# A language-model tower, one core: the expert stage's input scaled in its transposed form, with a weight row spread by DMA

## The chip, the cores and the metric

One NeuronCore of a Trainium2 chip runs the whole program. The metric is the device time of one execution in microseconds (us). Five engines work side by side, each through its own program in order: TensorE (PE, matrix products into PSUM), VectorE (DVE), ScalarE (ACT), GpSimd (POOL), and SyncE (SP), which here only issues DMAs and waits. They meet through counting semaphores.

## The reference, cut to what matters

Eight sequences of 512 tokens of width 128 go through a token-attention block, four layers of linear attention with a feed-forward, and last a stage of eight experts. Only the last one is touched:

```python
def _L0_ffn_ref(x, Wg, W1, b1, W2, b2):
    logits = jnp.einsum('btd,de->bte', x, Wg)
    probs = jax.nn.softmax(logits, axis=-1)
    top_p, _top_i = jax.lax.top_k(probs, K)
    top_p = top_p / jnp.sum(top_p, axis=-1, keepdims=True)
    b2_sum = jnp.sum(b2, axis=0)
    out = jnp.zeros_like(x)
    for i in range(K):
        w_in = x * top_p[..., i:i + 1]
        h = jax.nn.gelu(jnp.einsum('btd,edf->ebtf', w_in, W1) + b1[:, None, None, :], approximate=False)
        out = out + jnp.einsum('ebtf,efd->btd', h, W2) + b2_sum
    return out
```

K is 2 and there are 8 experts with 512 hidden columns each. Every expert sees every token, once weighted by the first gate weight and once by the second.

## The kernel before, in words

**The stage.** In the expert stage `experts(b)` treats one sequence b after another, eight in all; each engine has its own `experts`, and sequences 1 to 6 run as a loop. Inside, u counts 32 blocks of 128 hidden columns (8 experts, 4 blocks each). For one u, PE forms x·W1 of the first weighted input in three passes (L1549 to L1551: the input and the weight are split into a rounded part `hi` and a rest `lo`) three blocks ahead (`lead`); DVE multiplies that block by the ratio of the second gate weight to the first (`second`, L1018); ACT takes the gelu of both (L1249, L1250); DVE adds them into `hid` (L1037); PE multiplies `hid` by W2 (L1586). For the 16 blocks in `SPLIT`, `hid` is itself split into `hid_hi` and `hid_lo`, mostly by POOL (L587, L590), for five of them with the rounding on ACT (L1243), and PE multiplies them in three passes (L1564 to L1566) three blocks later (`SPLIT_LAG`).

**The gate of the next sequence.** While sequence b runs, the gate of b + 1 is worked out in small steps at fixed blocks u. The tables `AT` (for PE, ACT and DVE) and `GATE_AT` (for POOL) name the block behind whose work a step is written, and since each engine runs its program in order, that is the step's place on the engine. Ahead of u = 0 POOL adds the two inputs (`gate_sum`, L548); later DVE takes statistics, POOL normalises into `gx`, PE transposes `gx`, ACT copies it out as `gT` (the tile nrm1), PE forms the logits, and DVE takes the two largest (`gate_top`, u = 15). Then POOL works out `ratio` and `gden` (`gate_ratio`, behind the split of u = 15; L566, L567), and DVE the first gate weight `p1`, one column per 128 tokens (`gate_share`, u = 18, L861). POOL multiplies `gx` by `p1`, token on the partition (`gate_input`, behind the split of u = 18, L571); PE transposes the product (`input_transposes`, u = 21, helper line L263) into the PSUM bank `GTB`; ACT rounds it out as `x1_hi` (`input_hi`, u = 24, L1229), and DVE takes the rest `x1_lo` (`input_lo`, u = 26, L1012). PE waits for both (`x1_ready`) ahead of the first block of sequence b + 1, in its turn u = 29.

**The queue of SP.** `ratio_row` takes the ratio from a column per token to a row that lies on all partitions: when `gden` is ready, one DMA writes the 512 numbers to DRAM with their order turned (L307), SP waits for its landing, and a second DMA spreads that row over 128 partitions into `rb` (L312), and SP waits again. Then comes the store of the finished sequence (L317). Both happen once per gate, seven times in all (sequences 1 to 7; the gate of sequence 0 goes another way, ahead of the stage).

Of the kernel before, what the change touches and what calls it, by code (L numbers as in the profile page):

```python
# [7 lines left out]
P = 128  # L8
B = 8
S = 512  # L10
T = S // P
# [21 lines left out]

AT = dict(result_T=3, result=6, stats=2, gate_T=8, transposed=11, logits=12, top=15, share=18, input_T=21,
          input_hi=24, input_lo=26)
GATE_AT = dict(norm=1, ratio=15, input=18)

# [28 lines left out]
def build(nc, ids, emb, pos, consts, tok_w, tok_rows, attn_w, attn_bo, ffn_w, moe_up, moe_dn, moe_down, moe_c, out):  # L68
# [7 lines left out]
    with ctx:  # L76
# [92 lines left out]
        ratio = sb("ratio", [P, T])  # L169
        gden = sb("gden", [P, T])  # L170
        p1 = sb("p1", [P, T])

        gx, xs, gT = n[0], nrm[0], nrm[1][:, :, :].rearrange("p t d -> p (t d)")
        HB = [i % RING for i in range(len(SPLIT))]
        z2 = [hT[i] for i in range(2)]
# [3 lines left out]
        hid = [kT[0], kT[1], qT[0], qT[1]]  # L179

        ratio_rows = nc.dram_tensor("ratio_rows", (S,), F32, kind="Internal").ap()
        ps = ctx.enter_context(nc.psum_tensor("ps", [P, 8, 512], F32))

        def bank(i):
# [85 lines left out]
        def _(sp):  # L270
# [33 lines left out]
            def ratio_row(b, first=False):  # L304

                sp.wait_ge(gden_ready, b + 1)
                sp.dma_start(ratio_rows.rearrange("(t p) -> p t", p=P), ratio[:, :],  # L307
                             allow_slow_non_contiguous=True).then_inc(rb_row, 16)
                sp.wait_ge(rb_row, b * 16)
                if not first:  # L310
                    sp.wait_ge(mz2_ready, (b - 1) * (E * J))
                sp.dma_start(rb[:, turn(b)], ratio_rows.partition_broadcast(P)).then_inc(rb_ready, 16)  # L312
                sp.wait_ge(rb_ready, b * 16)

            def store(b):
                sp.wait_ge(out_ready, b + 1)
# [13 lines left out]
        def _(pool):  # L330
# [230 lines left out]
            def gate_ratio(stp, b, later=True):  # L561

                pool.wait_ge(gap_ready, b + 1)
                if later:
                    pool.wait_ge(rb_row, (b - 1) * 16)
                stp.done(pool.tensor_tensor(ratio[:, :], e_t[:, :], gap[:, :], ALU.pow))  # L566
                pool.tensor_tensor(gden[:, :], ratio[:, :], one_t[:, :], ALU.add).then_inc(gden_ready, 1)  # L567

            def gate_input(b):
                pool.wait_ge(p1_ready, b + 1)  # L570
# [22 lines left out]
            def experts(b, first=False, last=False):  # L593

                if not last:
                    stp = gate_steps(b + 1)
                    gate_sum(b + 1)
                for i, u in enumerate(SPLIT):
                    split_hidden(b, i, i >= RING or not first)
                    if not last:  # L600
                        if u == GATE_AT["norm"]:
                            gate_norm(stp, b + 1)
                        if u == GATE_AT["ratio"]:
                            gate_ratio(stp, b + 1, not first)
# [23 lines left out]
        def _(dve):  # L628
# [378 lines left out]
                layer_phases(layer)  # L1007
            layer_phases(LAYERS - 1, last=True)

            def input_lo(b):  # L1010
                dve.wait_ge(x1_hi_ready, b + 1)
                dve.tensor_tensor(x1_lo[:, turn(b)], bank(GTB), x1_hi[:, turn(b)].bitcast(F32),  # L1012
                                  ALU.subtract).then_inc(x1_ready, 1)

            def second(b, u):
# [9 lines left out]
            def experts(b, first=False, last=False):  # L1025
                for u in range(E * J):
                    if u + 1 < E * J:
                        second(b, u + 1)
                    elif not last:
                        dve.wait_ge(rb_ready, (b + 1) * 16)  # L1030
                        second(b + 1, 0)
                    if not first and u < 4 or u >= 4:
                        free = (u - 4) % (E * J)
                        if free in SPLIT:
                            dve.wait_ge(hid_split, (b if u >= 4 else b - 1) * len(SPLIT) + (SPLIT.index(free) + 1))
                    dve.wait_ge(mg_ready, b * (E * J) + (u + 1))
                    dve.tensor_tensor(hid[u % 4][:, :], bank(MZB[u % 4]), g2[u % 2][:, :], ALU.add).then_inc(mh_ready, 1)  # L1037
                    if u == AT["result"] and not first:
                        result(b - 1)
                    if not last:  # L1040
                        if u == AT["stats"]:
                            gate_stats(b + 1)
                        if u == AT["top"]:
                            gate_top(b + 1)
                        if u == AT["share"]:
                            gate_share(b + 1)
                        if u == AT["input_lo"]:
                            input_lo(b + 1)

            gate_share(0)  # L1050
            input_lo(0)
            dve.wait_ge(rb_first, 1)
            second(0, 0)
            experts(0, first=True)
# [7 lines left out]
        def _(act):  # L1062
# [161 lines left out]
            layer_phases(LAYERS - 1, last=True)  # L1224


            def input_hi(b):
                act.wait_ge(xs_ps, b + 1)
                act.activation(x1_hi[:, turn(b)], bank(GTB), ACT.Copy).then_inc(x1_hi_ready, 1)  # L1229

            def ratios(b):
                act.activation(rb[:, turn(b)], bank(GLB), ACT.Copy).then_inc(rb_first, 1)
# [12 lines left out]
            def experts(b, first=False, last=False):  # L1245
                for u in range(E * J):
                    act.wait_ge(mz2_ready, b * (E * J) + (u + 1))
                    b1 = c_moe[:, E + u:E + u + 1]
                    act.activation(bank(MZB[u % 4]), bank(MZB[u % 4]), ACT.Gelu, bias=b1)  # L1249
                    act.activation(g2[u % 2][:, :], z2[u % 2][:, :], ACT.Gelu, bias=b1).then_inc(mg_ready, 1)  # L1250
                    if u - 1 in ACT_HI:
                        round_hidden(b, u - 1, first)
                    if u == 1 and not first:
                        out_bias(b - 1)
                    if not last:
                        if u == AT["transposed"]:
# [5 lines left out]
            input_hi(0)  # L1262
            ratios(0)
            experts(0, first=True)
            with act.Fori(1, B - 1) as b:
# [6 lines left out]
        def _(pe):  # L1272
# [259 lines left out]
                layer_phases(layer)  # L1532
            layer_phases(LAYERS - 1, last=True)

            def input_transposes(b, first=False):

                pe.wait_ge(xs_ready, b + 1)
                ins = transposes(pe, GTB, lambda t: xs[:, t, :])
                if first:
                    for t in range(T):  # L1540
                        ins = pe.matmul(bank(GLB)[:, t * P:(t + 1) * P], ratio[:, t:t + 1].broadcast_to([P, P]), ident,
                                        start=True, stop=True)
                ins.then_inc(xs_ps, 1)

            def up(b, u):
# [23 lines left out]
            def experts(b, first=False, last=False):  # L1569
                for u in range(E * J):  # L1570
# [28 lines left out]
            input_transposes(0, True)  # L1599
# [78 lines left out]
```

## Time and profile before

| | before |
|---|---|
| median of 3 runs | 1120.31 us (1119.34 to 1120.66) |
| the profiled execution's own time | 1120.73 us |
| its span in the profile | 1118.8 us |
| PE busy over the span | 1042.7 us (93%) |
| DVE, ACT, POOL busy | 818.7, 731.4, 690.9 us |
| DMA issues of `ratio_rows` / `rb` | 7 / 7 |

The span runs from the first to the last instruction; the 1.9 us that the execution's own time has more lie around it. The expert stage takes the span from about 708 us to its end. Busy times of matmuls are pipelined with modelled ends, so a high share of PE is read together with the idle time in front of its instructions.

### The profile page before, as it was taken

The page shows a single profiled execution, that of the slowest core. Times are in us where ns is not written, and L with a number is a line of the kernel's source. Part 1 is how long each engine was busy: PE and PEld are TensorE (multiplying, and loading weights), DVE is VectorE, ACT ScalarE, POOL GpSimd, SP SyncE. Part 2 cuts the span into 40 slices and gives each one's busy share as a digit, 9 for nine tenths or more (in the row PEclk, how much of TensorE's full clock was granted, in tenths as well). Part 3 has the DMA queues.
Part 4 walks back from the last instruction along what each step waited for, and adds up shares of the span by engine and source line. Part 5 has one row for each costly group of instructions (what it writes and reads, how often), then busy time and mean ns, then how long its engine had stood idle before and what let it go on. Part 6 is the DMA issues. An engine that isn't in the chain of part 4 may idle for free.

```text
span 1118.8 us, 19548 instructions
## 1 busy us (share of the span) xinstructions
PE 1042.7 (93%) x5384; PEld 753.6 (67%) x5384; DVE 818.7 (73%) x2356; ACT 731.4 (65%) x1313; POOL 690.9 (62%) x1000
## 2 busy tenths in 40 slices
PE   5999888698999899898999899799999999999998
PEld 3766655586668766786668766576766667676765
DVE  2777888776656765677557753688888888888886
ACT  2333455465566655665566545598888888898887
POOL 7633367886328752677238631486868687786956
PEclk9999999799999999999999999999999999999999
DMA  5100000000000010000000000000000000000000
GB/s 164 38 1 0 1 0 19 1 0 13 29 20 1 0 41 1 19 0 12 28 19 1 1 1 0 1 11 10 11 9 9 9 9 9 19 9 9 9 10 10
DMA packets 14028, 15.55 MB, mean 14 GB/s; under 512 B 5152, under 2 KB 10144, under 8 KB 13856
## 3 DMA queue, kind: packets, MB, share of 16 engines
q1 hardware_dynamic: 12960, 12.93, 4.0%
q0 software_dynamic: 1024, 2.10, 0.7%
q8 instruction: 19, 0.31, 0.1%
q14 instruction: 25, 0.20, 0.1%
HBM read 12.91 MB, written 2.11 MB: 13 GB/s over the span
## 4 chain that ended last, share of the span: by engine, by line
PE 56%; issue 14%; POOL 13%; DVE 11%; ACT 4%; POOLq 1%; DMA 0%; DVEq 0%; ACTq 0%
PE ps L1586 8%; PE ps L1362 6%; PE ps L263 5%; PE ps L1549 4%; PE ps L1550 4%; PE ps L1551 4%; POOL cm L478 4%; PE ps L1414 3%; POOL rstd L340 2%; PE ps L1564 2%; PE ps L1566 2%; PE ps L1565 2%; PE ps L1447 2%; PE ps L1332 2%; PE ps L1457 2%
## 5 line engine op out<-in xcount | busy, mean ns | idle before, releaser
L1249 ACT ACTIVATE ps<-ps,c_moe 128x512 f32<-128x512 f32 x256 | 168.6, 659 | 45.4 <-DVE hT L1018 44.8
L1018 DVE TENSOR_TENSOR hT<-ps,rb 128x512 f32<-128x512 f32 x256 | 174.5, 682 | 13.7 <-PE ps L1551 13.0
L1250 ACT ACTIVATE pr<-hT,c_moe 128x512 f32<-128x512 f32 x256 | 183.5, 717 | 0.0
L1362 PE MATMUL ps<-g,w_f 128*128 128x512 f32 x320 | 164.0, 594 | 0.0
L1549 PE MATMUL ps<-x_hi,w_up_hi 128*128 (+1 forms) x256 | 148.6, 581 | 3.0 <-issue 1.6
L1127 ACT ACTIVATE g<-ps,w_f 128x512 f32<-128x512 f32 x160 | 108.4, 688 | 64.8 <-PE ps L1334 64.6
L338 POOL TENSOR_TENSOR st_nmean<-st_mv,minus_t 128x4 f32<-128x4 f32 x80 | 16.0, 200 | 173.4 <-DVE st_mv L645 173.4
L478 POOL TENSOR_TENSOR cm<-cm 128x136 f32<-128x136 f32 x192 | 90.7, 473 | 49.1 <-DVE cm L883 36.6
L1332 PE MATMUL ps<-x_hi,w_hi 128*128 128x512 f32 x160 | 102.5, 641 | 9.0 <-DVE x_lo L664 9.0
L1037 DVE TENSOR_TENSOR qT<-ps,pr 128x512 f32<-128x512 f32 x128 | 88.1, 688 | 20.0 <-ACT pr L1250 17.5
L1037 DVE TENSOR_TENSOR kT<-ps,pr 128x512 f32<-128x512 f32 x128 | 88.0, 687 | 19.5 <-ACT pr L1250 16.5
L1551 PE MATMUL ps<-x_hi,w_up_lo 128*128 (+1 forms) x256 | 100.9, 394 | 0.0
L1550 PE MATMUL ps<-x_lo,w_up_hi 128*128 (+1 forms) x256 | 100.8, 394 | 0.0
L830 DVE TENSOR_TENSOR x<-ps,x 128x512 f32 (+1 forms) x64 | 44.1, 689 | 76.7 <-PE ps L263 52.2
L590 POOL TENSOR_TENSOR hid_lo<-qT,hid_hi 128x512 fp32r<-128x512 f32 x72 | 93.0, 1291 | 4.7
L587 POOL TENSOR_TENSOR hid_hi<-qT,one_t 128x512 fp32r<-128x512 f32 x56 | 58.3, 1042 | 46.5 <-DVE qT L1037 46.5
L1586 PE MATMUL ps<-kT,w_down 128*128 128x512 f32 x144 | 74.3, 597 | 1.9 <-ACT yT L1236 1.0
L590 POOL TENSOR_TENSOR hid_lo<-kT,hid_hi 128x512 fp32r<-128x512 f32 x56 | 72.4, 1294 | 2.8
L1549 PEld LDWEIGHTS ps<-x_hi,w_up_hi 128*128 128x128 f32 x256 | 48.2, 188 | 38.1 <-issue 32.6
L263 PEld LDWEIGHTS ps<-con,n 128*128 128x128 f32 x352 | 42.9, 144 | 44.9 <-issue 39.0
L1085 ACT ACTIVATE hT<-ps,w_f 128x512 f32<-128x512 f32 x40 | 30.6, 776 | 64.4 <-PE ps L263 64.4
L1550 PEld LDWEIGHTS ps<-x_lo,w_up_hi 128*128 128x128 f32 x256 | 48.4, 189 | 31.6 <-issue 26.6
(156 smaller groups left out, 2618.2 us busy)
## 6 DMA issues: line engine op xcount, KB each, us to landing
w_f<-ffn_w SPq DMA_DIRECT2D x5, 515.5 KB, 3.3
w_up<-moe_up SPq DMA_DIRECT2D x4, 512.0 KB, 4.0
out<-h_tok SPq DMA_DIRECT2D x8, 256.0 KB, 2.3
rb<-ratio_rows SPq DMA_DIRECT2D x7, 256.0 KB, 5.0
w_la<-attn_w SPq DMA_DIRECT2D x4, 257.0 KB, 3.3
w_dn<-moe_dn SPq DMA_DIRECT2D x4, 256.0 KB, 4.2
w_down<-moe_down SPq DMA_DIRECT2D x1, 1024.0 KB, 10.1
x<-emb,idx POOLq DMA_INDIRECT x32, 2.5
```

The costliest lines, as they stand in the source:

```text
L478: ins = pool.tensor_tensor(cm[s][:, u, 0:CW], cm[s][:, u - 1, 0:CW], cm[s][:, u, 0:CW], ALU.add)
L590: pool.tensor_tensor(hid_lo[HB[i]][:, :], src, hid_hi[HB[i]][:, :].bitcast(F32), ALU.subtract).then_inc(hid_split, 1)
L1018: dve.tensor_tensor(z2[u % 2][:, :], bank(MZB[u % 4]), rb[:, turn(b)], ALU.mult).then_inc(mz2_ready, 1)
L1037: dve.tensor_tensor(hid[u % 4][:, :], bank(MZB[u % 4]), g2[u % 2][:, :], ALU.add).then_inc(mh_ready, 1)
L1249: act.activation(bank(MZB[u % 4]), bank(MZB[u % 4]), ACT.Gelu, bias=b1)
L1250: act.activation(g2[u % 2][:, :], z2[u % 2][:, :], ACT.Gelu, bias=b1).then_inc(mg_ready, 1)
L1332: pe.matmul(dst, w1_hi[:, w], h_hi[s], start=True, stop=False)
L1362: ins = pe.matmul(bank(YB[s]), w_f[:, FF + j * P:FF + (j + 1) * P], g[u % 4][:, :], start=(j == 0), stop=(j == J - 1))
L1549: pe.matmul(dst, w_up_hi[:, w], x1_hi[:, turn(b)], start=True, stop=False)
L1550: pe.matmul(dst, w_up_hi[:, w], x1_lo[:, turn(b)], start=False, stop=False)
L1551: pe.matmul(dst, w_up_lo[:, w], x1_hi[:, turn(b)], start=False, stop=True).then_inc(mz_ps, 1)
L1586: ins = pe.matmul(bank(MYB), w_down[:, w:w + P], hid[u % 4][:, :], start=(u == 0), stop=(u == E * J - 1))
```

## The change

The gate weight no longer scales `gx` ahead of a second transposition. Instead `p1` takes the way that the ratio takes: a DMA writes it to DRAM as a row (`p1_rows`), another spreads it over the partitions into the new tile `p1b`. POOL multiplies `gT`, the already transposed x of the logits, by `p1b` into `xT` (the tile nrm0), and ACT and DVE read `xT` from SBUF where they read the PSUM bank. POOL's step is written behind the split of u = 22 where it was behind that of u = 18; the steps of ACT and DVE stay at u = 24 and 26. Both DMAs are issued by SP behind those of the ratio and wait with the same two semaphores, whose counts now rise by 32 per gate. Sequence 0 keeps the old way.

```diff
-AT = dict(... share=18, input_T=21,
+AT = dict(... share=18,
-GATE_AT = dict(norm=1, ratio=15, input=18)
+GATE_AT = dict(norm=1, ratio=15, input=22)
...
+        p1b = sb("p1b", [P, S])
+        xT = nrm[0][:, :, :].rearrange("p t d -> p (t d)")
...
-                sp.wait_ge(rb_row, b * 16)
+                sp.wait_ge(rb_row, b * 32 - 16)
                 if not first:
                     sp.wait_ge(mz2_ready, (b - 1) * (E * J))
                 sp.dma_start(rb[:, turn(b)], ratio_rows.partition_broadcast(P)).then_inc(rb_ready, 16)
-                sp.wait_ge(rb_ready, b * 16)
+                sp.wait_ge(rb_ready, b * 32 - 16)
+
+                sp.wait_ge(p1_ready, b + 1)
+                sp.dma_start(p1_rows.rearrange("(t p) -> p t", p=P), p1[:, :],
+                             allow_slow_non_contiguous=True).then_inc(rb_row, 16)
+                sp.wait_ge(rb_row, b * 32)
+                sp.wait_ge(xs_ready, b)
+                sp.dma_start(p1b[:, :], p1_rows.partition_broadcast(P)).then_inc(rb_ready, 16)
+                sp.wait_ge(rb_ready, b * 32)
...
+            def gate_input_T(b):
+                pool.wait_ge(rb_ready, b * 32)
+                pool.wait_ge(gl_ps, b + 1)
+                pool.tensor_tensor(xT, gT, p1b[:, :], ALU.mult).then_inc(xs_ready, 1)
...
-                            gate_input(b + 1)
+                            gate_input_T(b + 1)
...
-                        dve.wait_ge(rb_ready, (b + 1) * 16)
+                        dve.wait_ge(rb_ready, (b + 1) * 32 - 16)
...
-                            input_hi(b + 1)
+                            input_hi(b + 1, xs_ready, xT)
...
-                        if u == AT["input_T"]:
-                            input_transposes(b + 1)
```

On SP's queue, from the last weight load to the second sequence of the stage, before:

```order
L302 DMA w_f<-ffn_w 128x1031 [waits yT_ready_1]
L307 DMA ratio_rows<-ratio 128x4x1 [waits gden_ready]
L312 DMA rb<-ratio_rows 128x512 [waits rb_row]
L317 DMA out<-h_tok 128x4x128 [waits out_ready,rb_ready]
L307 DMA ratio_rows<-ratio 128x4x1 [waits gden_ready]
L312 DMA rb<-ratio_rows 128x512 [waits mz2_ready,rb_row]
```

and with the change:

```order
L305 DMA w_f<-ffn_w 128x1031 [waits yT_ready_1]
L310 DMA ratio_rows<-ratio 128x4x1 [waits gden_ready]
L315 DMA rb<-ratio_rows 128x512 [waits rb_row]
L319 DMA p1_rows<-p1 128x4x1 [waits p1_ready,rb_ready]
L323 DMA p1b<-p1_rows 128x512 [waits xs_ready,rb_row]
L328 DMA out<-h_tok 128x4x128 [waits out_ready,rb_ready]
```

The write of `p1` stands behind the landing of `rb`, and the store of a finished sequence behind the landing of `p1b`.

On POOL, in the loop over sequences, from the split of u = 18 (in tile qT0) on, before:

```order
L587 TENSOR_TENSOR hid_hi3<-qT0,one_t 128x512 [waits mh_ready]
L589 REGISTER_ALU
L590 TENSOR_TENSOR hid_lo3<-qT0,hid_hi3 128x512 [waits hid_hi_ready]
L571 TENSOR_TENSOR nrm0<-n0,p1 128x512 [waits p1_ready]
L581 REGISTER_ALU
L583 REGISTER_ALU [waits hid_used]
L590 TENSOR_TENSOR hid_lo0<-qT1,hid_hi0 128x512 [waits act_hi_ready]
```

and with the change, from the split of u = 22 (in tile qT0 again) on:

```order
L603 TENSOR_TENSOR hid_hi2<-qT0,one_t 128x512 [waits mh_ready]
L605 REGISTER_ALU
L606 TENSOR_TENSOR hid_lo2<-qT0,hid_hi2 128x512 [waits hid_hi_ready]
L581 REGISTER_ALU
L583 TENSOR_TENSOR nrm0<-nrm1,p1b 128x512 [waits gl_ps,rb_ready]
L597 REGISTER_ALU
L602 REGISTER_ALU [waits hid_used]
L603 TENSOR_TENSOR hid_hi3<-qT1,one_t 128x512 [waits mh_ready]
```

The multiplication moved from between the splits of u = 18 and 19 to between those of u = 22 and 23, and it waits for a DMA (`rb_ready`) where it waited for DVE (`p1_ready`).

On ACT, in the same loop, around the rounding of the next input at u = 24, with the change (before, the same rows stood there, with the PSUM tile ps in place of nrm0 and a wait on PE's `xs_ps`):

```order
L1265 ACTIVATE ps<-ps,c_moe 128x512 [waits mz2_ready]
L1266 ACTIVATE pr10<-hT0,c_moe 128x512
L1245 ISA [waits xs_ready]
L1245 ACTIVATE x1_hi<-nrm0 128x512
L1263 REGISTER_ALU
L1265 ACTIVATE ps<-ps,c_moe 128x512 [waits mz2_ready]
L1266 ACTIVATE pr11<-hT1,c_moe 128x512
```

The place is the same; the rounding now waits for POOL's multiplication, and the gelus of u = 25 stand behind it.

## Rows read from the trace of the kernel before

**Rows 1.** The page: busy time by engine, share of the span.

```profile
PE 1042.7 (93%) x5384; PEld 753.6 (67%) x5384; DVE 818.7 (73%) x2356; ACT 731.4 (65%) x1313; POOL 690.9 (62%) x1000
```

**Rows 2.** Busy us by engine in 50 us; then granted clock, DMA share, GB/s.

```profile
core 0: us, PE busy (x) PEld busy (x) DVE busy (x) ACT busy (x) POOL busy (x), PEclk, DMA share, GB/s
900.00:950.00 50.00, 49.51 (x195) 34.32 (x194) 43.38 (x83) 43.14 (x72) 38.05 (x38) 1.00 0.04 11
```

**Rows 3.** Chain that ended last, 880 to 935: shares; one piece (start, us, what).

```profile
by line: PE ps L1586 23.9%; PE ps L1549 13.1%; PE ps L1551 11.8%; PE ps L1550 11.8%; PE ps L1566 6.8%; PE ps L1564 6.8%; PE ps L1565 6.8%; issue 3.4%; PE ps L1349 2.9%; ACT pr L1250 2.5%; PE ps L263 2.4%; DVE hT L1018 2.3%; DVE st L840 1.4%
897.57 0.44 PE ps L263 x4
```

**Rows 4.** Timeline (start us, us, ...) of SP's queue: first, fourth, last of seven pairs.

```profile
738.52 0.39 SPq L307 DMA_DIRECT2D ratio_rows<-ratio  x1
747.50 0.33 SPq L312 DMA_DIRECT2D rb<-ratio_rows  x1
890.74 0.36 SPq L307 DMA_DIRECT2D ratio_rows<-ratio  x1
901.03 0.33 SPq L312 DMA_DIRECT2D rb<-ratio_rows  x1
1042.88 0.36 SPq L307 DMA_DIRECT2D ratio_rows<-ratio  x1
1053.41 0.33 SPq L312 DMA_DIRECT2D rb<-ratio_rows  x1
```

**Rows 5.** DMA issues: those three broadcasts, and the stores; KB each, us to landing.

```profile
rb<-ratio_rows SPq DMA_DIRECT2D x1, 256.0 KB, 5.2
rb<-ratio_rows SPq DMA_DIRECT2D x1, 256.0 KB, 3.4
rb<-ratio_rows SPq DMA_DIRECT2D x1, 256.0 KB, 3.5
out<-h_tok SPq DMA_DIRECT2D x8, 256.0 KB, 2.3
```

**Rows 6.** Timeline of POOL around the fourth gate.

```profile
890.52 0.20 POOL L567 TENSOR_TENSOR gden<-ratio,one_t 128x4 f32<-128x4 f32 x1
894.48 1.05 POOL L571 TENSOR_TENSOR nrm<-n,p 128x512 f32<-128x512 f32 x1
900.22 1.29 POOL L590 TENSOR_TENSOR hid_lo<-qT,hid_hi 128x512 fp32r<-128x512 f32 x1
901.48 1.03 POOL L587 TENSOR_TENSOR hid_hi<-qT,one_t 128x512 fp32r<-128x512 f32 x1
```

**Rows 7.** Timeline of ACT: the rounding, and the gelus of u = 25.

```profile
899.66 0.59 ACT L1229 ACTIVATE x_hi<-ps 128x512 f32 x1
900.14 0.66 ACT L1249 ACTIVATE ps<-ps,c_moe 128x512 f32<-128x512 f32 x1
900.71 0.72 ACT L1250 ACTIVATE pr<-hT,c_moe 128x512 f32<-128x512 f32 x1
```

**Rows 8.** Timeline of DVE: the gate weight, and the sum of u = 25.

```profile
891.94 0.17 DVE L861 RECIPROCAL p<-gden 128x4 f32<-128x4 f32 x1
901.54 0.69 DVE L1037 TENSOR_TENSOR kT<-ps,pr 128x512 f32<-128x512 f32 x1 [0.45 <-POOL hid_lo L590]
```

**Rows 9.** Timeline of PE: the W2 product of u = 25.

```profile
902.74 1.02 PE L1586 MATMUL ps<-kT,w_down 128*128 128x512 f32 x2
```

**Rows 10.** PE in single us of an earlier stage: busy, granted clock, DMA, GB/s.

```profile
264.00:265.00 1.00, 0.00 (x0) 1.00 0.00 0
266.00:267.00 1.00, 1.00 (x7) 0.78 0.09 25
267.00:268.00 1.00, 1.00 (x6) 0.50 0.00 0
269.00:270.00 1.00, 1.00 (x5) 0.51 0.00 0
270.00:271.00 1.00, 1.00 (x9) 1.00 0.00 0
```

More of the change, by code:

```diff
@@ L31 @@
 POOL_STEPS = dict(ta=4, tf_0=2, tf_1=12, la_front=10, la_back=4, lf=2, mg=4)
-AT = dict(result_T=3, result=6, stats=2, gate_T=8, transposed=11, logits=12, top=15, share=18, input_T=21,
+AT = dict(result_T=3, result=6, stats=2, gate_T=8, transposed=11, logits=12, top=15, share=18,
           input_hi=24, input_lo=26)
-GATE_AT = dict(norm=1, ratio=15, input=18)
+GATE_AT = dict(norm=1, ratio=15, input=22)
 SPLIT = [1, 7, 9, 10, 12, 13, 15, 18, 19, 21, 22, 23, 24, 26, 27, 28]
@@ L181, in build @@
         ratio_rows = nc.dram_tensor("ratio_rows", (S,), F32, kind="Internal").ap()
+        p1_rows = nc.dram_tensor("p1_rows", (S,), F32, kind="Internal").ap()
         ps = ctx.enter_context(nc.psum_tensor("ps", [P, 8, 512], F32))
@@ L564, in gate_ratio @@
                 if later:
-                    pool.wait_ge(rb_row, (b - 1) * 16)
+                    pool.wait_ge(rb_row, (b - 1) * 32)
                 stp.done(pool.tensor_tensor(ratio[:, :], e_t[:, :], gap[:, :], ALU.pow))
                 pool.tensor_tensor(gden[:, :], ratio[:, :], one_t[:, :], ALU.add).then_inc(gden_ready, 1)
+            def gate_input_T(b):
+                pool.wait_ge(rb_ready, b * 32)
+                pool.wait_ge(gl_ps, b + 1)
+                pool.tensor_tensor(xT, gT, p1b[:, :], ALU.mult).then_inc(xs_ready, 1)
             def gate_input(b):
@@ L1008, in _, with input_lo @@
             layer_phases(LAYERS - 1, last=True)
-            def input_lo(b):
+            def input_lo(b, src):
                 dve.wait_ge(x1_hi_ready, b + 1)
-                dve.tensor_tensor(x1_lo[:, turn(b)], bank(GTB), x1_hi[:, turn(b)].bitcast(F32),
+                dve.tensor_tensor(x1_lo[:, turn(b)], src, x1_hi[:, turn(b)].bitcast(F32),
                                   ALU.subtract).then_inc(x1_ready, 1)
@@ L1047, in experts @@
                         if u == AT["input_lo"]:
-                            input_lo(b + 1)
+                            input_lo(b + 1, xT)
             gate_share(0)
-            input_lo(0)
+            input_lo(0, bank(GTB))
             dve.wait_ge(rb_first, 1)
@@ L1224, in _, with input_hi @@
             layer_phases(LAYERS - 1, last=True)
-            def input_hi(b):
-                act.wait_ge(xs_ps, b + 1)
-                act.activation(x1_hi[:, turn(b)], bank(GTB), ACT.Copy).then_inc(x1_hi_ready, 1)
+            def input_hi(b, ready, src):
+                act.wait_ge(ready, b + 1)
+                act.activation(x1_hi[:, turn(b)], src, ACT.Copy).then_inc(x1_hi_ready, 1)
             def ratios(b):
@@ L1258, in experts @@
                         if u == AT["input_hi"]:
-                            input_hi(b + 1)
+                            input_hi(b + 1, xs_ready, xT)
             act.wait_ge(setup_dve, 2)
-            input_hi(0)
+            input_hi(0, xs_ps, bank(GTB))
             ratios(0)
@@ L1533, in _, with first_input @@
             layer_phases(LAYERS - 1, last=True)
[L1535 to L1542, printed above, removed]
+            def first_input():
+                pe.wait_ge(xs_ready, 1)
+                transposes(pe, GTB, lambda t: xs[:, t, :])
+                for t in range(T):
+                    ins = pe.matmul(bank(GLB)[:, t * P:(t + 1) * P], ratio[:, t:t + 1].broadcast_to([P, P]), ident,
+                                    start=True, stop=True)
                 ins.then_inc(xs_ps, 1)
@@ L1594, in experts @@
                             logits(b + 1)
-                        if u == AT["input_T"]:
-                            input_transposes(b + 1)
                 ins.then_inc(my_ps, 1)
-            input_transposes(0, True)
+            first_input()
             pe.wait_ge(d_down, 16)
```

## The prediction

> **What bounds the kernel now.** I read the page first: PE is the busiest engine, 1042.7 us or 93% of the span, DVE next with 73% [rows 1]. The change lies in the expert stage alone, so I asked for busy time by stretches of 50 us there: PE is busy 49.51 of 50 us, DVE 43.38, ACT 43.14, POOL 38.05, at the full granted clock of 1.00 (2.4 GHz) [rows 2]. The chain that ended last says the same of 880 to 935 us: the six lines of expert products (L1586, L1549 to L1551, L1564 to L1566) hold most of it, and ACT and DVE appear with 2 to 3% each [rows 3]. So in this stage a microsecond in which PE waits is a microsecond of the kernel: no other bound lies far below it in which the loss could hide, and no slack of PE can win it back.
>
> The next view is the timeline of each engine around the gate of one sequence, the fourth. Its clock starts at 890.74, when SP issues the write of the ratio, right after POOL's `gden` (890.52 + 0.20) [rows 4, 6]. I count from there ("+"). DVE has `p1` at 892.11, +1.4 [rows 8]. POOL scales x at 894.48, +3.7 [rows 6]; ACT rounds the transposed product at 899.66, +8.9, and goes on to the gelus of u = 25 at 900.14 and 900.71 [rows 7]; DVE adds that block at 901.54 [rows 8], and PE multiplies it at 902.74, +12.0 [rows 9].
>
> The last view is SP's queue. The write of 512 numbers as single elements is slow to return: between its issue and that of the broadcast, which waits for it, lie 8.98, 10.29 and 10.53 us in the first, fourth and last gate [rows 4]. The broadcasts land 5.2, 3.4 and 3.5 us after their issue [rows 5]. The two together take 14.2, 13.7 and 14.0 us: a slow write is followed by a fast broadcast. The pair costs 14.0 us. Before, that was hidden: `rb` is needed only at the end of the sequence.
>
> **The change part by part.**
>
> *Removed on PE:* four transposes per gate, one piece of 0.44 us on the chain [rows 3], seven times 3.1 us. That would be the gain, since PE is the bound. *Removed on POOL:* one multiplication of 1.05 us [rows 6].
>
> *Added on POOL:* the same multiplication with two full operands. The nearest row is `hid_lo`, also two full operands, 1.29 us [rows 6]; the old one had 1.05, which is the lower bound. *ACT and DVE* read `xT` from SBUF where they read PSUM; the rows of the trace with a 128x512 tile take 0.59 to 0.72 us on ACT [rows 7] and 0.69 on DVE [rows 8] whatever they read, so I count nothing, with 0.1 us either way.
>
> *Added on SP:* the same pair again, of the same shapes, and behind the first. SP waits for `rb` to land, then issues the write of `p1`, waits, issues the broadcast, waits. `p1` itself has long been ready at +1.4 and does not matter. With 14.0 us for each pair, `p1b` lands at +28.0. Bounds: 13.7 and 14.2 per pair, so +27.4 to +28.4.
>
> For the write I weigh a rule against the trace. The rows say 9 to 10.5 us until the waiting instruction is released [rows 4]. The Trainium skill, DMA: Bandwidth & Descriptors, section Anatomy of one DMA, gives a DMA a fixed cost of about 2.0 us plus its bytes over the bandwidth. By that each write would take about 2 us and `p1b` would land near +11 with the fast broadcasts of the trace; it is a rule fitted on another path, the rows are of this very instruction, and I go by the rows.
>
> *What waits for it.* POOL stands at its multiplication behind the split of u = 22, which ended at 901.51 [rows 6], +10.8, or 1.05 us earlier without the old one ahead of it; it stands there until +28.0, and the splits of u = 23 on are queued behind. ACT stands at its rounding, u = 24, from +8.9 on, with all later gelus behind it. DVE then waits for the gelus of u = 25, and PE, which has gone through the first product of u = 28 and the split product of u = 22, waits for `hid` of u = 25. So the whole stage stops, and it stops once per gate.
>
> *Restart.* POOL multiplies from +28.0 to +29.3. With 0.1 us of handing over (ACT ends at 901.43, DVE starts at 901.54 [rows 7, 8]) ACT begins its rounding at +29.4. The gelus of u = 25 end 1.77 us later (899.66 to 901.43 [rows 7]), at +31.2; DVE's sum takes 0.1 + 0.69, to +32.0; PE goes on at +32.1. Before, it was there at +12.0 [rows 9]. The delay is **20.1 us**. The transposes saved lie ahead of this wait and only make it longer: their gain is zero, its cover being the stall itself. From PE's return to the next `gden` the work is what it was, and PE sets its pace.
>
> *The clock.* After some 20 us of idling PE will be found at the lower level. In an earlier stage PE was idle in the microsecond from 264, and the granted clock then read 0.78, 0.50 and 0.51 in the rows from 266, 267 and 269 while PE was fully busy, and 1.00 again from 270 [rows 10]: some 3.4 us at 1.2 GHz, in which half of the work is lost, **1.7 us** per gate. Bounds: 0.8 and 2.5 us, half as much and half again.
>
> *The sum.* (20.1 + 1.7) x 7 gates = 152.6 us. Made against the profiled execution's 1120.73 us that is 1273.3; it stands 0.4 us above the median of the runs, 1120.31, so the forecast is **1273 us**. The gate of sequence 0 is untouched, and nothing after the last gate changes.
>
> *The bounds of this case.* Low: pairs of 13.7 (0.6 less), a clock loss of 0.8, and 0.5 us won because ACT, DVE and POOL come out of the stop with less behind them: 19.8 x 7, 1259 us. High: pairs of 14.2 (0.4 more), 2.5 us of clock, and 0.5 us of extra waits: 23.5 x 7, 1285 us.
>
> **The rivals.**
>
> *A slow restart.* POOL leaves the stop with the splits of u = 23 on still ahead of it; if PE must wait for them once more, each gate costs one split more, 1.03 + 1.29 = 2.3 us [rows 6], and PE, idle again, may stay at 1.2 GHz for longer. 2.3 x 7 = 16 us: 1289. For it speaks that POOL runs from 900.22 into 901.48 without a gap [rows 6]. Against it: POOL's split of u = 23 needs until about +31.7, before PE is back at all.
>
> *A short second pair.* The second write may return as fast as the stores of the output do, 2.3 us [rows 5], and the broadcast in 3.4: 5.7 in place of 14.0, 8.3 x 7 = 58 us less, 1215. Against it: all three writes shown of the same shape needed 9 us or more. The skill's fixed cost, cited above, would point this way.
>
> *Hidden, and a little faster.* The other side: `p1b` lands before ACT comes to its rounding, so nobody waits, and PE keeps the saved 0.44 us per gate: 1120.3 - 3.1 = 1117 us. It decides at +7.5 (8.9 less the multiplication and the handing over). The fastest two pairs that the rows allow make +27.4, and no row of a first pair is near 7.5. That the transposes are not removed after all is excluded, since the order of PE has none there.
>
> **How the numbers follow.** The forecast's case gets 0.82, the slow restart 0.13, the short second pair 0.04, hidden 0.01. The range of 1253 to 1293 us holds the first with its bounds and most of the second; the other two stay outside with 0.05. A change within 0.2% (2.2 us), about what a measurement of this kernel can tell from none, would need a delay that just eats the gain; no case gives that, and I leave it 0.005. Faster by more: the hidden case, 0.01. Slower: 0.985.
>
> **What would show it.** In the changed profile: SP's four issues of one gate at 0, +9 to +10.5, +14 and +23 to +24.5, and POOL's multiplication at +28; ACT's rounding at about +29.4 with an idle time of 20 us before it that ends with POOL; PE idle for some 20 us once per gate, seven times, and the granted clock at 0.5 for a few microseconds after; the gates 72 us apart where they were 50.7 (738.52 to 1042.88, six steps [rows 4]). Wrong would be: a second write that returns at once, a PE idle time clearly shorter than ACT's, a second wait of PE on POOL behind the first, or a clock that stays up.

## The result, and the profile after

The changed kernel takes 1267.8 us (median of 4 runs, 1266.76 to 1268.75), the kernel before 1119.82 us beside it (4 runs). The ratio is 1.1318, with a 95% interval of 1.13 to 1.1336: slower by 148.0 us, where 152.6 were forecast. The profiled execution took 1268.75 us, its span is 1266.9.

The page of the changed kernel, first the busy times that answer to [rows 1]:

```profile
PE 1054.0 (83%) x5356; PEld 759.0 (60%) x5356; DVE 820.0 (65%) x2356; ACT 734.7 (58%) x1313; POOL 697.3 (55%) x1000
```

No engine has more work than 12 us above before; all of their shares fell. The time is idle time, and the list of waits of the expert stage (engine and line, whom it waited for: us in total, times, the longest) says whose:

```profile
engine line waited for: us in total, times, longest us
DVE kT L1053 <- ACT pr L1266: 155.9, 45, 21.0
...
ACT x_hi L1245 <- POOL nrm L583: 138.6, 7, 20.4
PE ps L1601 <- DVE kT L1053: 138.5, 7, 20.3
POOL nrm L583 <- DMA p1b<-p_rows: 117.8, 7, 17.3
```

Read from below: seven times POOL waits for the landing of `p1b`, ACT for POOL's product, DVE for ACT's gelu, PE for DVE's sum. PE loses 138.5 us, 19.8 per gate. POOL's own wait for the DMA is shorter, 117.8 us. That difference looks like bookkeeping here; the first experiment shows that it is not.

The timeline of SP's queue, for the first, the fourth and the last gate, answers to [rows 4]:

```profile
738.48 0.39 SPq L310 DMA_DIRECT2D ratio_rows<-ratio  x1
...
954.53 0.36 SPq L310 DMA_DIRECT2D ratio_rows<-ratio  x1
963.17 0.33 SPq L315 DMA_DIRECT2D rb<-ratio_rows  x1
968.27 0.36 SPq L319 DMA_DIRECT2D p_rows<-p  x1
976.72 0.33 SPq L323 DMA_DIRECT2D p1b<-p_rows  x1
...
1169.80 0.36 SPq L310 DMA_DIRECT2D ratio_rows<-ratio  x1
```

The gates stand 71.9 us apart (six steps from 738.48 to 1169.80) where they were 50.7. Counted from 954.53, the fourth gate's issues lie at +8.64, +13.74 and +22.19. The rest of that gate is in the timeline of the other engines (start, us; in brackets the idle time before and who ended it), and answers to [rows 6 to 9]:

```profile
981.99 1.26 POOL L583 TENSOR_TENSOR nrm<-nrm,p1b 128x512 f32<-128x512 f32 x1 [16.88 <-DMA p1b<-p_rows]
...
983.43 0.63 ACT L1245 ACTIVATE x_hi<-nrm 128x512 f32 x1 [19.87 <-POOL nrm L583]
...
985.34 0.69 DVE L1053 TENSOR_TENSOR kT<-ps,pr 128x512 f32<-128x512 f32 x1 [20.46 <-ACT pr L1266]
...
986.09 1.22 PE L1601 MATMUL ps<-kT,w_down 128*128 128x512 f32 x1 [19.83 <-DVE kT L1053]
```

POOL multiplies at +27.5, ACT rounds at +28.9, PE is back at +31.6, where +28.0, +29.4 and +32.1 were forecast. The clock follows in windows (busy us by engine, then the granted clock), as in [rows 10]:

```profile
970.00:980.00 10.00, 0.00 (x0) 0.00 (x0) 0.00 (x0) 0.00 (x0) 0.00 (x0) 0.50 0.02 2
...
988.00:990.00 2.00, 2.00 (x6) 1.61 (x5) 2.00 (x4) 1.16 (x3) 1.92 (x2) 0.50 0.00 0
990.00:991.00 1.00, 1.00 (x5) 0.77 (x4) 0.80 (x2) 1.00 (x3) 1.00 (x2) 0.89 0.00 0
```

From 970 to 980 every engine stands still; PE comes back at 986.1 and runs at half of its clock until some 4 us later.

### The profile page after: what moved, and what is told of

Same layout as the page of the kernel before. It is cut to its first block, busy times and chain, and to the rows that moved or that the text cites. A ratio compares the mean times of both kernels' runs of the same rounds, so it can differ in the third digit from the quotient of the medians.

```text
span 1266.9 us, 19533 instructions
## 1 busy us (share of the span) xinstructions
PE 1054.0 (83%) x5356; PEld 759.0 (60%) x5356; DVE 820.0 (65%) x2356; ACT 734.7 (58%) x1313; POOL 697.3 (55%) x1000
## 4 chain that ended last, share of the span: by engine, by line
issue 35%; PE 29%; POOL 22%; DVE 9%; ACT 3%; POOLq 1%; DMA 0%; DVEq 0%; ACTq 0%
POOL hid_hi L603 6%; PE ps L1378 5%; PE ps L266 4%; POOL cm L489 3%; POOL hid_lo L606 3%; PE ps L1430 3%; POOL rstd L351 2%; PE ps L1601 2%; PE ps L1463 2%; PE ps L1447 2%; PE ps L1348 1%; PE ps L1473 1%; PE ps L1349 1%; PE ps L1350 1%; ACT pr L1266 1%
## 5 line engine op out<-in xcount | busy, mean ns | idle before, releaser
L1601 PE MATMUL ps<-kT,w_down 128*128 128x512 f32 x144 | 81.6, 650 | 140.4 <-DVE kT L1053 139.3
L1564 PE MATMUL ps<-x_hi,w_up_hi 128*128 (+1 forms) x256 | 152.0, 594 | 1.6 <-issue 1.6
L1601 PEld LDWEIGHTS ps<-kT,w_down 128*128 128x128 f32 x144 | 27.3, 200 | 151.9 <-DVE kT L1053 142.8
L603 POOL TENSOR_TENSOR hid_hi<-qT,one_t 128x512 fp32r<-128x512 f32 x56 | 60.9, 1087 | 51.8 <-DVE qT L1053 51.8
L1245 ACT ACTIVATE x_hi<-nrm 128x512 f32 (+1 forms) x7 | 4.4, 630 | 138.6 <-POOL nrm L583 138.6
L583 POOL TENSOR_TENSOR nrm<-nrm,p1b 128x512 f32<-128x512 f32 x7 | 8.8, 1262 | 117.8 <-DMA p1b<-p_rows 117.8
```

The source lines that it names most:

```text
L603: pool.tensor_tensor(hid_hi[HB[i]][:, :], src, one_t[:, 0:1].broadcast_to([P, S]), ALU.mult).then_inc(hid_hi_ready, 1)
L1564: pe.matmul(dst, w_up_hi[:, w], x1_hi[:, turn(b)], start=True, stop=False)
L1601: ins = pe.matmul(bank(MYB), w_down[:, w:w + P], hid[u % 4][:, :], start=(u == 0), stop=(u == E * J - 1))
```

## The experiments

Times are medians; each ratio is to the kernel before, run beside it. The three kernels without a ratio were executed once. no_wait, place18, pool_short and lo_psum leave out the first gate weight of sequences 1 to 7, and grouped_write gives it to other tokens; the rest compute the whole. "Input steps" are POOL's multiplication, ACT's rounding and DVE's rest of the next sequence's input; that rest is the tile `x_lo`.

| run | what it has | us | ratio, 95% interval |
|---|---|---|---|
| no_wait | no wait for the DMA | 1147.09 | 1.0246 (1.0231 to 1.0261) |
| late_input | input steps 2 to 5 blocks later | 1231.4 | one execution |
| both_writes | the two writes together | 1188.6 | one execution |
| grouped_write | second write in runs of four numbers | 1215.03 | one execution |
| warm_pe | PE kept busy in the stop | 1260.3 | 1.1258 (1.1234 to 1.1283) |
| place18 | no wait, POOL's old place | 1123.17 | 1.0022 (1.0013 to 1.0031) |
| pool_short | as place18, multiplication of 1.05 us | 1127.22 | 1.0062 (1.005 to 1.0075) |
| lo_psum | as pool_short, DVE's rest from PSUM | 1120.6 | 1.0006 (0.9997 to 1.0015) |
| early_gate | whole, gate earlier | 1125.9 | 1.0047 (1.0033 to 1.0061) |
| dve_mult | whole, early, DVE multiplies in SBUF | 1128.33 | 1.0079 (1.0067 to 1.0091) |
| dve_psum | whole, early, DVE multiplies in PSUM | 1117.65 | 0.9978 (0.9969 to 0.9987) |
| dve_psum2 | the same, strides exchanged | 1114.92 | 0.9956 (0.9942 to 0.997) |

### What the stop consists of

**no_wait** keeps all four DMAs and POOL's place and takes away what POOL waits for:

```diff
...
-                pool.wait_ge(rb_ready, b * 32)
                 pool.wait_ge(gl_ps, b + 1)
-                pool.tensor_tensor(xT, gT, p1b[:, :], ALU.mult).then_inc(xs_ready, 1)
+                pool.tensor_tensor(xT, gT, p1c[:, :], ALU.mult).then_inc(xs_ready, 1)
```

> Leaves out the gate weight of sequences 1 to 7: POOL multiplies by a tile of ones that is set once at the start, so it waits for no DMA; both DMAs of p1 are still issued, into a tile that nobody reads. Theory (the whole loss is the wait for p1b): the time falls to that of the kernel before less the transposes, 1119.8 - 3.1 = about 1117 us, between 1115 and 1120, and PE never idles 20 us. Rival (the two added DMAs on SP, the multiplication with two full operands or its place between the splits of u = 22 and 23 cost time by themselves): it stays well above 1120, in the extreme near 1268.

It took 1147.09 us: 120.7 us of the loss went, and 27 us stayed. The rival had named POOL's place as one of three possible causes. The timeline in the fourth gate, whose ratio write SP issues at 901.64:

```profile
912.18 1.29 POOL L583 TENSOR_TENSOR nrm<-nrm,p1c 128x512 f32<-128x512 f32 x1
...
913.64 0.63 ACT L1245 ACTIVATE x_hi<-nrm 128x512 f32 x1 [2.98 <-POOL nrm L583]
...
916.30 1.13 PE L1601 MATMUL ps<-kT,w_down 128*128 128x512 f32 x2 [2.94 <-DVE kT L1053]
```

POOL multiplies without any wait (no bracket), at +10.5, because it has the splits up to u = 22 to do first. ACT has stood at its rounding for 2.98 us when it gets the product, and PE loses 2.94, in the seven gates 20.6 us. So behind the wait for the DMA lies a second one, for POOL's place. The DMA had only hidden it: in the changed kernel ACT waits 138.6 - 117.8 = 20.8 us longer than POOL, and in no_wait ACT's wait for POOL is 20.7 us in all.

The clock falls behind this short stop too. PE is back at 916.30 (busy us of PE, then the granted clock):

```profile
916.00:917.00 1.00, 0.70 (x3) 1.00 0.25 2
917.00:918.00 1.00, 1.00 (x4) 0.77 0.00 0
918.00:919.00 1.00, 1.00 (x4) 0.50 0.00 0
...
920.00:921.00 1.00, 1.00 (x4) 0.52 0.00 0
921.00:922.00 1.00, 1.00 (x6) 1.00 0.00 0
```

How much of the 27 us beyond the 20.6 this clock makes was not measured.

**late_input** leaves the DMAs alone and gives them more time: POOL's step behind the split of u = 27, those of ACT and DVE at u = 28.

```diff
-          input_hi=24, input_lo=26)
-GATE_AT = dict(norm=1, ratio=15, input=22)
+          input_hi=28, input_lo=28)
+GATE_AT = dict(norm=1, ratio=15, input=27)
```

> POOL's multiplication stands behind the split of u = 27, ACT's rounding and DVE's rest at u = 28. Theory (each gate loses what p1b is late at the first place that PE needs): p1b still lands at +27.4, and the engines run on to the first block of the next sequence, which PE reaches at about +16.7 in the kernel before. The rest is ready at +27.4 + 1.3 + 0.6 + 0.7 = +30, so PE idles 13 to 14 us per gate in place of 19.6, and the kernel takes 1268 - 7 x 6 = about 1226 us (1215 to 1235). Rival (the loss is a fixed price of the DMA pair, or of the restart, wherever it is awaited): 1268 us.

1231.4 us. PE now waits ahead of sequence b + 1 itself, for DVE's rest:

```profile
PE ps L1564 <- DVE x_lo L1028: 100.8, 7, 15.0
```

14.4 us per gate for 19.8: the steps moved later take their share off, and the DMAs still end too late for the sequence.

**both_writes** issues the write of `p1` right behind that of the ratio, and `p1b` ahead of `rb`:

```diff
                 sp.dma_start(ratio_rows.rearrange("(t p) -> p t", p=P), ratio[:, :],
                              allow_slow_non_contiguous=True).then_inc(rb_row, 16)
+                sp.wait_ge(p1_ready, b + 1)
+                sp.dma_start(p1_rows.rearrange("(t p) -> p t", p=P), p1[:, :],
+                             allow_slow_non_contiguous=True).then_inc(rb_row, 16)
+                sp.wait_ge(rb_row, b * 32)
...
```

> SP issues the write of p1 right behind that of the ratio, waits for both, then issues both broadcasts, p1b first. Theory (the two pairs cost twice because they stand one behind the other): both rows are back at about +10.5 to +12, both broadcasts land at +15 to +17, PE idles 7 to 9 us per gate, 1268 - 7 x 11 = about 1190 us (1175 to 1205). Rival (the two writes share one slow path and add up to 18 us wherever they are issued): p1b at +22 to +24, about 1235 us.

1188.6 us. Its queue, in the fourth gate:

```profile
919.03 0.37 SPq L310 DMA_DIRECT2D ratio_rows<-ratio  x1
920.44 0.36 SPq L313 DMA_DIRECT2D p_rows<-p  x1
928.86 0.33 SPq L317 DMA_DIRECT2D p1b<-p_rows  x1
929.24 0.43 SPq L320 DMA_DIRECT2D rb<-ratio_rows  x1
```

Two slow writes side by side both returned within 9.8 us of the first issue. POOL's semaphore counts both broadcasts, so that POOL still waits for the later one, `rb`. The order that the change gave them, one pair behind the other's landing, cost 1267.8 - 1188.6 = 79 us.

**grouped_write** gives the second write runs of four numbers from each partition. The tokens then stand in another order in the row, which POOL uses as it is.

```diff
-                sp.dma_start(p1_rows.rearrange("(t p) -> p t", p=P), p1[:, :],
-                             allow_slow_non_contiguous=True).then_inc(rb_row, 16)
+                sp.dma_start(p1_rows.rearrange("(p t) -> p t", p=P), p1[:, :]).then_inc(rb_row, 16)
```

> The write of p1 alone puts the four numbers of a partition side by side in DRAM, so the row has its tokens in another order (each token gets the weight of another one). Theory (the write is slow because its 512 elements go out singly): that write returns in 2 to 4 us in place of 8.5, the first one stays slow, p1b lands at +20 to +22, and the kernel takes 1268 - 7 x 6 = about 1226 us (1215 to 1235). Rival (a small write to DRAM is slow by itself, whatever its layout): 1268 us.

1215.03 us, at the lower edge of what was expected. SP's own waits show the two forms of the same 2 KB beside each other:

```profile
SPq L315 <- DMA ratio_rows<-ratio: 60.9, 7, 10.5
...
SPq L322 <- DMA p_rows<-p: 8.9, 7, 2.6
```

8.7 us per write number by number, 1.3 us in runs of four, where 2 to 4 were expected. It is the cutting into single numbers that costs.

**warm_pe** lets PE multiply something useless while it would stand:

```diff
+                    if u == 25 and not last:
+                        for _ in range(80):
+                            pe.matmul(bank(GTB), w_up_hi[:, 0:P], x1_hi[:, turn(b)], start=True, stop=True)
```

> In its turn u = 25, ahead of the wait, PE does 80 products more of 128x128 by 128x512 into a PSUM bank that is free there; nothing reads them. At 0.234 us each they fill 18.7 of the 19.6 us in which PE would idle. Theory (1.4 to 2 us per gate go to the lower clock behind the stop): the granted clock stays at 1.00 and the kernel wins 7 x 1.4 = 10 us, about 1258 us (1252 to 1261). Rival (what is lost beside the idle time is the refilling of the engines, not the clock): 1268 us, with the clock at 1.00.

1260.3 us at a mean clock of 0.989, where the changed kernel had 0.933. The stop is as long as in the changed kernel (ACT waits 138.9 us for POOL where it waited 138.6), but PE leaves it at full speed. So 7.5 us of the 148, or 1.1 per gate, were the clock. At full speed PE also meets a wait behind the stop, 0.5 us per gate, that the changed kernel does not have:

```profile
PE ps L1564 <- DVE kT L1053: 3.7, 7, 0.6
```

### Where the gain of the transposes went

**place18** is no_wait with POOL's multiplication back behind the split of u = 18.

```diff
-GATE_AT = dict(norm=1, ratio=15, input=22)
+GATE_AT = dict(norm=1, ratio=15, input=18)
```

> As the run with the tile of ones (the gate weight of sequences 1 to 7 is left out, the DMAs stay), with POOL's multiplication back behind the split of u = 18. Theory (the 27 us that the first such run lost come from the place behind the split of u = 22, which POOL only reaches at +10.5, when ACT has been at its rounding since +8.6): ACT no longer waits, and what is left is the gain of the transposes, 7 x 0.44 = 3 us: about 1117 us (1115 to 1119). Rival (the 27 us come from the multiplication with two full operands or from the DMAs): about 1147 us.

1123.17 us: POOL's place was 23.9 of the 27 us, and the 1117 expected did not come. Without any wait for the DMA or for POOL's place the kernel is still slower than before, by 0.13 to 0.31%, though PE has the transposes less. That the multiplication now takes 1.29 us instead of 1.05 was the first guess, and **pool_short** removes that, with one column of ones in place of the full tile:

```diff
-                pool.tensor_tensor(xT, gT, p1c[:, :], ALU.mult)
+                pool.tensor_tensor(xT, gT, one_t[:, 0:1].broadcast_to([P, S]), ALU.mult)
```

> As the run with the tile of ones behind the split of u = 18, but POOL multiplies by a broadcast column of ones, an instruction of 1.05 us as in the kernel before, in place of 1.29 (the gate weight of sequences 1 to 7 is left out, the DMAs stay). So against the kernel before only the four transposes per gate are gone and the DMAs added. Theory (from the split of u = 18 on POOL runs without a gap and PE waits for its splits, so what PE saves there is given back): the time of the kernel before within 1 us, ratio 0.999 to 1.001. Rival (PE is the bound and keeps what it saves): 3 us less, ratio 0.997.

Both numbers were missed: with the shorter multiplication the kernel became slower, 1127.22 us. Its timeline at u = 26 shows another thing:

```profile
905.64 1.29 POOL L605 TENSOR_TENSOR hid_lo<-kT,hid_hi 128x512 fp32r<-128x512 f32 x1
...
905.68 1.80 DVE L1027 TENSOR_TENSOR x_lo<-nrm,x_hi 128x512 f32 x1
...
906.89 1.49 POOL L602 TENSOR_TENSOR hid_hi<-qT,one_t 128x512 fp32r<-128x512 f32 x1
...
908.12 0.66 ACT L1264 ACTIVATE ps<-ps,c_moe 128x512 f32<-128x512 f32 x1 [1.96 <-DVE hT L1033]
...
908.73 0.50 PE L1563 MATMUL ps<-x_hi,w_up_hi 128*128 x1 [0.63 <-DVE qT L1052]
```

DVE's rest `x_lo`, 0.68 us in before and in the changed kernel, starts 0.04 us after POOL's split here, takes 1.80 and ends 0.55 us behind that split; POOL's next one takes 1.49 where 1.04 is usual; then ACT and PE wait for DVE. The mean of the rest is 1.77 us here. In place18 it is 0.98, which mixes two cases: 1.81 in the one gate of six where it starts 0.03 us behind a split of POOL, and 0.79 to 0.82 in the other five, where it starts near the end of one split and some 0.2 us ahead of the next, which then takes 1.74 for 1.30. In the changed kernel the order is the other one, DVE first, and there POOL pays:

```profile
987.66 0.68 DVE L1028 TENSOR_TENSOR x_lo<-nrm,x_hi 128x512 f32 x1
...
987.82 1.42 POOL L603 TENSOR_TENSOR hid_hi<-qT,one_t 128x512 fp32r<-128x512 f32 x1 [0.71 <-DVE qT L1053]
```

**lo_psum** tests that with one edit to pool_short: DVE reads the same values from the PSUM bank, where the transposed x still lies.

```diff
-                            input_lo(b + 1, xT)
+                            input_lo(b + 1, bank(GTB))
```

> As pool_short (POOL multiplies by ones behind the split of u = 18, so the first gate weight is not applied from sequence 1 on), with one edit: DVE takes the rest x1_lo from the PSUM bank, which holds the same values, and not from xT in SBUF. Theory (the rest, with both operands in SBUF, and POOL's splits slow each other): the rest takes 0.68 us again where it took 1.80, POOL's splits beside it 1.04 and 1.29, PE's idle time on DVE around u = 27 and 28 goes, and the time falls from 1127.2 to 1117 us (1116 to 1120): before, less 0.44 us of transposes x 7. Rival (where the operands lie is not the cause, PE simply has no 3 us to give): 1124 to 1128.

The rest took 0.68 us in every gate (the group below holds six of the seven; us in total and mean ns behind the bar), and the time fell by 6.6 us to 1120.6:

```profile
L1027 DVE TENSOR_TENSOR x_lo<-ps,x_hi 128x512 f32 x6 | 4.1, 680 | 0.0
```

The collision is shown. The other half of the theory fell: 1117 us was expected, and the kernel with no transposes, no wait and no collision stands level with before. That is the theory on record for pool_short, which that run's collision had covered: what PE saves, it gives back in waits behind POOL's splits. lo_psum's list of waits from 740 to 1044 us has PE waiting where the kernel before has nearly none (there 1.2 and 0.5 us on DVE's kT, and no line on POOL):

```profile
PEld ps L1578 <- POOL hid_lo L605: 2.9, 11, 0.4
...
PE ps L1563 <- DVE kT L1052: 2.6, 6, 0.6
...
PEld ps L1600 <- DVE kT L1052: 1.2, 5, 0.4
PEld ps L1563 <- DVE kT L1052: 0.7, 2, 0.6
```

and its timeline at the blocks behind u = 25 (start, us) shows the place:

```profile
901.26 0.69 DVE L1052 TENSOR_TENSOR kT<-ps,pr 128x512 f32<-128x512 f32 x1 [0.49 <-POOL hid_lo L605]
901.28 0.19 PEld L1578 LDWEIGHTS ps<-hid_hi,w_dn_hi 128*128 128x128 f32 x1 [0.26 <-POOL hid_lo L605]
...
902.01 0.30 PEld L1600 LDWEIGHTS ps<-kT,w_down 128*128 128x128 f32 x2 [0.19 <-DVE kT L1052]
...
907.17 0.50 PE L1563 MATMUL ps<-x_hi,w_up_hi 128*128 x1 [0.45 <-DVE kT L1052]
```

PE comes 0.4 us earlier and meets POOL's split and DVE's sum, which have not become faster. The sum waits for POOL in before too, 0.45 us [rows 8]. The gates stand 50.8 us apart, as before.

### A version that does gain

**early_gate** is the whole computation with the gate's steps up to the weight `p1` four to five blocks earlier and both writes out together, as in both_writes, so that both pairs of DMAs end in time:

```diff
-AT = dict(... gate_T=8, transposed=11, logits=12, top=15, share=18,
-          input_hi=24, input_lo=26)
-GATE_AT = dict(norm=1, ratio=15, input=22)
+AT = dict(... gate_T=4, transposed=7, logits=8, top=11, share=13,
+          input_hi=25, input_lo=26)
+GATE_AT = dict(norm=1, ratio=10, input=21)
```

> Computes all of it. The gate's steps stand earlier (transposition u = 4, copy 7, logits 8, largest two 11, ratio behind the split of u = 10, weight 13), both writes go out together, p1b is spread first and has a semaphore of its own, POOL multiplies behind the split of u = 21, ACT rounds at u = 25. Theory (only being late costs): gden comes some 7.5 us earlier, p1b lands at +13.5 to +15 of that, +6 to +8 on the old count, POOL is at its multiplication at about +7.5 to +8, ACT at +10.7: nobody waits, 1116 to 1121 us, at best 3 us under the kernel before. Rival (the earlier steps make PE or POOL wait at other places, or p1b is still late by 1 to 4 us): 1125 to 1160 us.

1125.9 us: of the waits for a DMA one of 0.2 us is left, the loss is down to 5 us (before took 1121.02 beside it), and there is no gain. The rest collides here too, with a mean of 1.47 us. **dve_mult** takes the multiplication from POOL to DVE (u = 19), with the gate as early and ACT's and DVE's steps at u = 22 and 24. It sends the write of `p1` ahead of that of the ratio and in the grouped form, putting the tokens in order again by a stride of four in what DVE reads:

```diff
+                dve.tensor_tensor(xs[:, :, :], nrm[1][:, :, :],
+                                  p1b[:, :].rearrange("d (p t) -> d t p", t=T), ALU.mult).then_inc(xs_ready, 1)
```

> Computes all of it. The write of p1 goes out first and grouped (four numbers of a partition side by side), and DVE multiplies, reading p1b in steps of four elements, at u = 19; the gate's steps stand as in the run with the early gate, and the slow write of the ratio comes after p1b has landed. POOL has no multiplication any more. Theory (what is left to lose is POOL's time in the stretch from u = 18 on): PE keeps the 0.44 us per gate and POOL's 1.05 us are gone from the stretch that it paces, DVE carries 0.69 us more: 1114 to 1119 us, under the kernel before. Rival (DVE, with 43 of 50 us busy, gives back what POOL saves, or the earlier gate costs 3 to 5 us by itself): 1121 to 1127 us.

1128.33 us, a miss: DVE's two operations with both operands in SBUF take 2.01 and 1.32 us. **dve_psum** lets DVE multiply x in place in its PSUM bank, and ACT and DVE read that bank:

```diff
+                gx = bank(GTB).rearrange("d (t p) -> d t p", t=T)
+                dve.tensor_tensor(gx, gx, p1b[:, :].rearrange("d (p t) -> d t p", t=T), ALU.mult).then_inc(xs_ready, 1)
...
-                            input_lo(b + 1, xT)
+                            input_lo(b + 1, bank(GTB))
```

> The whole computation. As dve_mult (early gate, grouped write of p1), but DVE multiplies the transposed x in place in its PSUM bank, ACT rounds that bank and DVE takes the rest from it, so that of these only p1b is read from SBUF, with a stride of four elements. Theory of the collision: the multiplication takes 0.7 us where it took 2.0, the rest 0.68 where it took 1.32, and the time is 1115 to 1119 us. Rival (DVE has no 0.7 us to give in this stage, or the stride itself costs): 1121 to 1126.

**dve_psum2** differs by the order in which the same product is walked through:

```diff
-                gx = bank(GTB).rearrange("d (t p) -> d t p", t=T)
+                gx = bank(GTB).rearrange("d (t p) -> d p t", t=T)
-                ... p1b[:, :].rearrange("d (p t) -> d t p", t=T), ...
+                ... p1b[:, :].rearrange("d (p t) -> d p t", t=T), ...
```

> As dve_psum, with the stride moved: p1b is read element after element, and the PSUM bank with a stride of 128 elements. If a stride in SBUF was what made the multiplication take 2.0 us, it takes 0.7 here and more in dve_psum; if the collision was, both take 0.7. Time as dve_psum by the theory, 1115 to 1119; rival 1121 to 1126.

1117.65 and 1114.92 us: both a little faster than before, dve_psum by 0.13 to 0.31% and dve_psum2 by 0.3 to 0.58%. The groups of DVE's instructions in the stretch from 740 to 1110 us (us in total and mean ns behind the bar) show why, first dve_mult, then dve_psum, then dve_psum2:

```profile
L1018 DVE TENSOR_TENSOR nrm<-nrm,p1b 128x512 f32<-128x512 f32 x7 | 14.0, 2007 | 0.0
...
L1023 DVE TENSOR_TENSOR x_lo<-nrm,x_hi 128x512 f32 x6 | 7.9, 1325 | 0.0
```

```profile
L1019 DVE TENSOR_TENSOR ps<-ps,p1b 128x512 f32<-128x512 f32 x7 | 7.6, 1088 | 0.0
...
L1023 DVE TENSOR_TENSOR x_lo<-ps,x_hi 128x512 f32 x6 | 4.1, 679 | 0.0
```

```profile
L1019 DVE TENSOR_TENSOR ps<-ps,p1b 128x512 f32<-128x512 f32 x6 | 4.1, 690 | 0.0
...
L1023 DVE TENSOR_TENSOR x_lo<-ps,x_hi 128x512 f32 x6 | 4.1, 680 | 0.0
```

dve_psum's multiplication was expected at 0.7 us; that it took 1.09 is the stride, as dve_psum2 shows. In dve_psum2 PE's waits for POOL's `hid_lo` are down to one of 0.2 us in 740 to 1044 us, and the gates stand 50.0 us apart: 0.73 less than before, more than the 0.44 of the transposes. POOL has 1.05 us less to do per gate, and the gate's steps lie elsewhere; which of the two gives the other 0.3 us was not told apart.

## Why the prediction was right, and where not

**The stop.** It came as worked out: SP's two pairs in series, POOL behind them, ACT, DVE and PE behind POOL, once per gate. The pair was put at 14.0 us; in the fourth gate the two measured 13.74 and, up to POOL's start, 13.7, so that `p1b` came 0.5 us early and PE's delay was 31.6 - 12.0 = 19.6 us where 20.1 stood. Over seven gates that is 3.5 of the 4.6 us by which the sum was too high. The rest of the cycle, from PE's return to the next gate, took 71.9 - 31.6 = 40.3 us, 1.6 more than the 50.7 - 12.0 = 38.7 before, and here 1.7 stood for the clock. That this came so near is in part luck: the clock gave back only 1.1 per gate in warm_pe, where PE at full speed ran into a wait for DVE, against "PE sets its pace"; for the other 0.5 the sum had no term, and no run says what it was.

**The second write.** The rival of a short second pair did not come: the second write took 8.45 us (968.27 to 976.72). The prediction weighed the Trainium skill, DMA: Bandwidth & Descriptors, section Anatomy of one DMA, which gives about 2.0 us plus the bytes over the bandwidth, fitted on DMAs that GpSimd issues. Here the measurement decides against it for a write cut into 512 single numbers, while the grouped write of the same bytes kept SP waiting for 1.3 us on average, below that figure.

**The slow restart** did not come either: POOL had its next split done (983.21 to 985.59) before PE was back.

**The hidden case was worked out wrongly.** "It decides at +7.5 (8.9 less the multiplication and the handing over)" took ACT's place as the last one. POOL's place is at +10.5, and the prediction had that number, as "+10.8, or 1.05 us earlier", in another paragraph. A DMA that is not waited for at all gives 1147 us (no_wait) and not 1117, and one that lands at +7.5 can't do better with the steps where they are. The same blindness cost nothing in the sum, since +28 lies behind both.

**The gain of the transposes.** "That would be the gain, since PE is the bound" is the second step that failed, and it too was hidden by the stop. Two things stand against it. The step "so I count nothing" for reading SBUF in place of PSUM held for DVE in the changed kernel (0.68 us, with POOL's split beside it paying 0.4) but fails where POOL's split starts first: 1.80 us. And with that removed (lo_psum) the 0.44 us per gate still came back as waits for POOL and DVE behind u = 22. A busy share of 49.51 of 50 us [rows 2] says that PE is nearly always at work; it does not say that the engines feeding it have room to be asked earlier.

**What the 148 us were.** From run to run: 1267.8 - 1147.1 = 120.7 for the DMA, 1147.1 - 1123.2 = 23.9 for POOL's place, and the 3.4 that place18 still loses. lo_psum, without the collision and the longer multiplication, stands level with before; but in the changed kernel DVE's rest is not slowed (0.68 us), so the 3.4 is not shown to be a part of its loss. In PE's terms the changed kernel has 138.5 us of waiting, of which 20.6 stay in no_wait and belong to POOL's place, and 7.5 of clock; about 2 us are open. The clock's share can't be put down to the DMA alone, since it falls in no_wait too. Nothing came back for the transposes.

## What to carry to other kernels

When a step waits for several things, work out all of their arrival times, also those that are not last: the second to last is the floor that stays when the last is removed. Moving work off the busiest engine paid nothing here while its suppliers did not deliver earlier (lo_psum); look at who waits for whom in the microseconds behind the removed work, not at the mean busy share. And where an operand lies is part of an instruction's price: with one of two in PSUM, DVE kept 0.68 us beside a working POOL.

## What the runs showed of the hardware that was not expected

*DVE and POOL.* A 128x512 subtraction of DVE with both operands in SBUF took 0.68 us when it started ahead of POOL's split (which then took 1.42 for 1.04) and 1.80 when it started 0.04 us behind one; with one operand in PSUM it took 0.68 in every gate of lo_psum. The Trainium skill, SBUF — State Buffer, section Who interferes with whom, has the rule: a DVE instruction with two SBUF inputs contends with a GpSimd instruction that reads SBUF, whoever issues first holds the shared ports, and with at most one SBUF input, outside DVE's two-port modes, there is no contention. The traces agree, with 1.80 against 0.68 us.

*A stride in what DVE reads.* Beside a PSUM operand, `p1b` read at every fourth number took 1.09 us for 128x512 (dve_psum), read in order 0.69 (dve_psum2), though there the PSUM bank was read and written with a stride of 128 numbers.

*Small writes.* 2 KB to DRAM as 512 single numbers held SP for 8.7 us, as 128 runs of four for 1.3, and two of the slow ones, 1.4 us apart, were both back 9.8 us after the first.

*The clock after a short stop.* In no_wait PE stood for 2.94 us, came back at the full clock, and then ran at the lower of its two levels (1.2 and 2.4 GHz) from about 917.5 to 921, while it was fully busy. After the 19.83 us of the changed kernel it came back at the lower level and stayed there for some 4 us. So the longer stop was not followed by much more time at the lower level.
